# A depthwise convolution taken straight from PSUM, with the gate's products moved behind its taps

## The edit

The convolution reads its input in PSUM. `xc` products of one batch and one half now fill two neighbouring banks, 1,024 tokens. ScalarE multiplies them by the last tap's weight (the token's own), adds the bias and writes `xc`; VectorE adds the three other taps, each over the 1,024 tokens less the shift. The padded buffer goes. The gates (`z`) take the banks that the taps have left: chunks 0 and 1 behind the taps of batch 0, chunks 2 and 3 between and behind the `delta` products of batch 0. VectorE makes the magnitudes of chunks 0 and 1 by masking the sign bit. Silu over `xc`, and so the projections' waits, go by batch.

```diff
+        xc_banks = [[two_banks(CPB * (NH * b + h)) for h in range(NH)] for b in range(B)]
+        z_banks = [two_banks(at) for at in (0, 2, 0, 6)]
...
-                for c in range(NC):
-                    b, q = divmod(c, CPB)
-                    for tap in range(TAPS):
+                for b in range(B):
+                    for back in range(1, TAPS):
                         for h in range(NH):
-                            shifted = xc_pre[:, h, b, q * CH + tap:q * CH + tap + CH]
-                            w = conv_w_sb[:, h, tap:tap + 1]
-                            if tap == 0:
-                                dve.wait_ge(M["xc_pre_ready"], NH * c + h + 1)
-                                step = nc.vector.tensor_scalar(xc[:, h, chunk[c]], shifted, w, conv_b_sb[:, h:h + 1],
-                                                               ALU.mult, ALU.add)
+                            if back == 1:
+                                dve.wait_ge(M["tap_ready"], NH * b + h + 1)
                             else:
-                                dve.wait_ge(M["conv_step"], NH * (TAPS * c + tap - 1) + h + 1)
-                                step = nc.vector.scalar_tensor_tensor(
-                                    out=xc[:, h, chunk[c]], in0=shifted, scalar=w, in1=xc[:, h, chunk[c]],
-                                    op0=ALU.mult, op1=ALU.add)
-                            step.then_inc(M["conv_step"], 1)
+                                dve.wait_ge(M["conv_step"], NH * (PAD * b + back - 2) + h + 1)
+                            rest = xc[:, h, b * L + back:(b + 1) * L]
+                            nc.vector.scalar_tensor_tensor(
+                                out=rest, in0=xc_banks[b][h][:, 0:L - back], scalar=conv_w_sb[:, h, PAD - back:TAPS - back],
+                                in1=rest, op0=ALU.mult, op1=ALU.add).then_inc(M["conv_step"], 1)
...
+                for c in range(CPB):
+                    dve.wait_ge(M["v_psum"], c + 1)
+                    nc.vector.tensor_scalar(soft(c).bitcast(I32), v_banks[c].bitcast(I32), (1 << 31) - 1, None,
+                                            ALU.bitwise_and).then_inc(M["soft_abs_ready"], 1)
...
+                def last_tap(b, h):
+
+                    act.wait_ge(M["xc_psum"], CPB * (NH * b + h + 1))
+                    nc.scalar.activation(xc[:, h, batch[b]], xc_banks[b][h], ACT.Identity, bias=conv_b_sb[:, h:h + 1],
+                                         scale=conv_w_sb[:, h, PAD:TAPS]).then_inc(M["tap_ready"], 1)
...
                 deviation(act, M["norm"], batch_tiles[1], 2)
-                hold(0, NH)
+                for h in range(NH):
+                    last_tap(0, h)
                 act.wait_ge(M["norm"]["shift_ready"], 2)
                 for j in range(HALF, NT):
                     normalise_scalar(M["norm"], x_row, j)
                 evacuate(2)
-                hold(1)
                 evacuate(3)
+                for h in range(NH):
+                    last_tap(1, h)
                 nc.scalar.preload_act_table(ACT.Silu)
+                silu_conv(0, 0)
                 silu_gate(0)
-                hold(2)
-                silu_conv(0)
+                silu_conv(0, 1)
                 silu_gate(1)
-                silu_conv(1)
-                hold(3)
+                ranks(0)
+                ranks(1)
+                silu_conv(1, 0)
                 silu_gate(2)
-                ranks(0)
+                silu_conv(1, 1)
                 silu_gate(3)
-                magnitude(0)
-                silu_conv(2)
-                ranks(1)
-                silu_conv(3)
                 nc.scalar.preload_act_table_set("natural_log_exp_and_others")
                 nc.scalar.activation(A_sb[:], A_sb[:], ACT.Exp).then_inc(M["A_exp"], 1)
                 exponential(0)
                 hold_B(0, B_bank[0])
-                magnitude(1)
                 exponential(1)
...
                 turn_xn(0)
                 turn_xn(1)
-                inner(0)
-                inner(1)
-                gates(0)
+                for h in range(NH):
+                    for c in range(CPB):
+                        inner(c, h)
                 turn_xn(2)
                 turn_xn(3)
-                inner(2)
+                for h in range(NH):
+                    for c in range(CPB, NC):
+                        inner(c, h)
+                gates(0)
                 gates(1)
-                inner(3)
-                gates(2)
-                gates(3)
...
                 project(0)
+                project(1)
                 delta(0)
-                project(1)
+                gates(2)
                 delta(1)
-                pe.wait_ge(M["bc_ready"], CPB)
+                gates(3)
+                pe.wait_ge(M["silu_z_ready"], 3)
                 turn_B(0, B_bank[0])
```

More of the change, by code:

```diff
@@ L181, in macaron_kernel @@
         at_tile = tiles2.bitcast(BF16).rearrange("p (j a t) -> p j a t", a=2, t=SLOT_TILES)
-        xc_pre, _, soft_early = carve(
-            (P, NH, B, PAD + L), (P, (8 + SCALED_RING) * CPB * CH - NH * B * (PAD + L)), (P, CPB, NH, CH))
+        _, soft_early = carve((P, (8 + SCALED_RING) * CPB * CH), (P, CPB, NH, CH))
         proj_sb = xnT[0:BC + 1, :].rearrange("p (c t) -> p c t", c=NC)
@@ L242, in macaron_kernel @@
         M = {n: sem(f"m_{n}") for n in (
-            "A_exp", "neg_A_ready", "pads_clear", "xc_psum", "z_psum", "xc_pre_ready", "silu_z_ready",
+            "A_exp", "neg_A_ready", "pads_clear", "xc_psum", "z_psum", "tap_ready", "silu_z_ready",
             "conv_step", "xc_ready", "proj_psum", "dtxT_dve", "hC_last", "v_psum", "soft_abs_ready", "soft_exp_ready",
@@ L1180, in _ @@
                 pool.wait_ge(M["pads_clear"], 1)
[L1181 to L1185, removed]
+                for b in range(B):
+                    pool.wait_ge(M["z_psum"], CPB * (b + 1))
+                    nc.gpsimd.memset(proj_sb[BC:BC + 1, b * CPB:(b + 1) * CPB, :], 1.0).then_inc(M["pads_clear"], 1)
+                    pool.wait_ge(M["pads_clear"], b + 2)
                 recurrence_gpsimd(pool)
@@ L1198, in _ @@
                 norm_rstd(dve, M["norm"], batch_tiles[1], 2)
-                dve.wait_ge(M["pads_clear"], 2)
-                for c in range(NC):
-                    b, q = divmod(c, CPB)
-                    for tap in range(TAPS):
+                for b in range(B):
+                    for back in range(1, TAPS):
                         for h in range(NH):
-                            shifted = xc_pre[:, h, b, q * CH + tap:q * CH + tap + CH]
-                            w = conv_w_sb[:, h, tap:tap + 1]
-                            if tap == 0:
-                                dve.wait_ge(M["xc_pre_ready"], NH * c + h + 1)
-                                step = nc.vector.tensor_scalar(xc[:, h, chunk[c]], shifted, w, conv_b_sb[:, h:h + 1],
-                                                               ALU.mult, ALU.add)
-                            else:
-                                dve.wait_ge(M["conv_step"], NH * (TAPS * c + tap - 1) + h + 1)
-                                step = nc.vector.scalar_tensor_tensor(
-                                    out=xc[:, h, chunk[c]], in0=shifted, scalar=w, in1=xc[:, h, chunk[c]],
-                                    op0=ALU.mult, op1=ALU.add)
-                            step.then_inc(M["conv_step"], 1)
+                            if back == 1:
+                                dve.wait_ge(M["tap_ready"], NH * b + h + 1)
+                            else:
+                                dve.wait_ge(M["conv_step"], NH * (PAD * b + back - 2) + h + 1)
[3 more added lines that the diff above has]
+                                in1=rest, op0=ALU.mult, op1=ALU.add).then_inc(M["conv_step"], 1)
                 def error(c):
@@ L1284, in silu_gate, with silu_conv @@
                     nc.scalar.activation(silu_z[:, c * GROUP:(c + 1) * GROUP, :].rearrange("p j m -> p (j m)"),
-                                         two_banks(NG + 2 * (c % 2)),
+                                         z_banks[c],
                                          ACT.Silu).then_inc(M["silu_z_ready"], 1)
-                def silu_conv(c):
-                    act.wait_ge(M["conv_step"], NH * TAPS * (c + 1))
-                    nc.scalar.activation(xc[:, :, chunk[c]], xc[:, :, chunk[c]], ACT.Silu).then_inc(M["xc_ready"], 1)
+                def silu_conv(b, h):
+                    act.wait_ge(M["conv_step"], NH * (PAD * (b + 1) - 1) + h + 1)
+                    nc.scalar.activation(xc[:, h, batch[b]], xc[:, h, batch[b]], ACT.Silu).then_inc(M["xc_ready"], 1)
                 def ranks(c):
@@ L1360, in turn_xn, with inner @@
                     last.then_inc(M["norm"]["xnT_psum"], 1)
-                def inner(c):
+                def inner(c, h):
+                    b, q = divmod(c, CPB)
                     pe.wait_ge(M["norm"]["xnT_ready"], c + 1)
[L1365 to L1369, removed]
```

(39 more changed lines are left out.)

## The program it belongs to

```python
xz = x @ W_in                                  # 128 -> 2 x 256
xc, z = jnp.split(xz, 2, axis=-1)
xp = jnp.pad(xc, ((0, 0), (D_CONV - 1, 0), (0, 0)))
xc = sum((xp[:, k:k + Lseq, :] * conv_w[:, k] for k in range(D_CONV))) + conv_b   # 4 taps
xc = jax.nn.silu(xc)
dbl = xc @ W_x
dt_r = dbl[..., :DT_RANK]
Bm = dbl[..., DT_RANK:DT_RANK + D_STATE]
Cm = dbl[..., DT_RANK + D_STATE:]
dt = jax.nn.softplus(dt_r @ W_dt + b_dt)
...                                            # the recurrence over the tokens, from dt, xc, Bm and Cm
y = y * jax.nn.silu(z)
```

## The kernel as it stood

| | |
|---|---|
| median of 3 runs | 454.57 us (454.0 to 455.44) |
| profiled execution | 455.5 us, span 453.8 us, granted TensorE clock 0.939 |
| busy share of the span | TensorE 86%, VectorE 71%, ScalarE 58%, GpSimd 56% |
| convolution on VectorE | 122.15 to 142.4 us of the span |
| first exponential of softplus on ScalarE | 145.03 us |
| first scan on VectorE | 169.80 us |

### One profiled run, no edit

One profiled execution on the slowest core, in us unless ns is written; L12 is line 12 of the kernel. 1 busy time (PEld: TensorE's weight loads), 2 busy tenths in 40 slices (PEclk: granted clock), 3 DMA queues, 4 the chain that ended last, 5 costly groups with the idle time before them and its releaser, 6 DMA issues. The chain is left out here.

```text
span 453.8 us, 8632 instructions
## 1 busy us (share of the span) xinstructions
PE 392.1 (86%) x3044; PEld 360.0 (79%) x3044; DVE 324.1 (71%) x501; ACT 262.5 (58%) x486; POOL 252.9 (56%) x184
## 2 busy tenths in 40 slices
PE   8888999994998868999999799999755887997894
PEld 7887898993763467899988799998755887997794
DVE  4934445451897999999998799999669744454552
ACT  3223334331597979999999599997253213333330
POOL 5063576643001008999999799999600054565633
PEclk9688999997799989999999699999995889999998
DMA  7927781202100483443534433443080311111100
GB/s 219 315 51 224 220 296 37 47 25 81 36 1 7 121 60 71 136 157 118 172 119 154 134 114 123 146 146 105 33 337 1 95 32 31 41 44 44 35 27 28
DMA packets 42731, 47.48 MB, mean 105 GB/s; under 512 B 13313, under 2 KB 34370, under 8 KB 42178
## 3 DMA queue, kind: packets, MB, share of 16 engines
q1 hardware_dynamic: 39746, 40.80, 29.6%
q0 software_dynamic: 2944, 6.13, 5.6%
HBM read 37.38 MB, written 9.54 MB: 103 GB/s over the span
## 5 line engine op out<-in xcount | busy, mean ns | idle before, releaser
L858 POOL TENSOR_TENSOR w_sb<-phase,w_sb 128x1024 f32<-128x1024 f32 x62 | 144.9, 2394 | 38.0 <-DVE phase L934 38.0
L934 DVE TENSOR_TENSOR_SCAN phase<-phase,psum 128x1024 f32<-128x1024 f32 x64 | 142.0, 2270 | 5.3 <-PE psum L1072 5.0
L648 PE MATMUL psum<-phase 128*128 128x128 f32 x736 | 92.5, 280 | 0.3 <-issue 0.3
L648 PEld LDWEIGHTS psum<-phase 128*128 128x128 f32 x736 | 88.8, 197 | 0.4 <-issue 0.4
L376 POOL DMA_INDIRECT phase<-token_rows,token_row x46 | 46.9, 1020 | 70.0 <-DVE token_row L481 56.6
L985 ACT ACTIVATE phase<-dtxT,B_cols 128x256 f32<-128x256 f32 x192 | 80.2, 505 | 3.7 <-PE psum L1072 3.7
L1090 PE MATMUL psum<-ident,w_sb 128*128 128x128 f32 x512 | 69.7, 281 | 7.4 <-DVE silu_z L927 3.5
L995 ACT ACTIVATE phase<-dt,neg_A 128x1024 f32<-128x1024 f32 x64 | 70.2, 1147 | 1.2 <-DVE phase L934 1.2
L1090 PEld LDWEIGHTS psum<-ident,w_sb 128*128 128x128 f32 x512 | 57.9, 143 | 13.4 <-POOL w_sb L858 9.6
L563 ACT ACTIVATE phase<-psum 128x512 f32<-128x512 f32 x46 | 27.4, 596 | 66.1 <-PE psum L648 42.9
L502 DVE TENSOR_TENSOR phase<-phase,psum 128x512 f32<-128x512 f32 x46 | 31.5, 685 | 45.7 <-PE psum L648 32.6
(11 more groups left out here) (171 smaller groups left out, 407.2 us busy)
## 6 DMA issues: line engine op xcount, KB each, us to landing
w_sb<-c_rows SPq DMA_DIRECT2D x32, 512.0 KB, 3.8
w_sb<-ffn_w SPq DMA_DIRECT2D x16, 512.0 KB, 7.9
B_diag<-dt SPq DMA_DIRECT2D x4, 1024.0 KB
phase<-B_diag SPq DMA_DIRECT2D x32, 128.0 KB, 3.7
token_rows<-x_tok SPq DMA_DIRECT2D x8, 264.0 KB, 5.1
w_sb<-ffn_w SPq DMA_DIRECT2D x8, 256.0 KB, 7.8
x_tok<-attn_x SPq DMA_DIRECT2D x4, 256.0 KB, 4.2
x_tok<-x_rows SPq DMA_DIRECT2D x4, 256.0 KB, 3.9
```

The costliest lines, as they stand in the source:

```text
L648: last = nc.tensor.matmul(psum[:, 2 * k + part, c * P:(c + 1) * P], w1_tile[:, t % W1_RING, part * F + c * P:part * F + (c + 1) * P], xsT_ ...
L858: nc.gpsimd.tensor_tensor(hC[:, k % HC_RING, :], H[:, k % H_RING, :], C_sb[:, j % C_RING, :], ALU.mult).then_inc(M["hC_ready"], 1)
L934: nc.vector.tensor_tensor_scan(H[:, k % H_RING, :], dA[:, k % DECAY_RING, :], dBx_bank[k % SLOTS], 0.0, ALU.mult, ALU.add).then_inc(M["sca ...
```

## Expected

VectorE was taken to decide, waiting for ScalarE's exponential; late projection and gates put that 5.9 us later, less a little for the magnitude moved off ScalarE, so about 5.6 us: 460.1 us, between 457.0 and 463.0.

## Measured

The kernel now needs 1.9% more time.

The changed kernel takes 463.52 us (median of 10 runs, 460.14 to 465.98) against 455.22 us (median of 10), a ratio of 1.0188 with a 95% interval of 1.0152 to 1.0224: slower by about 8 us. Medians are over all runs of a comparison, ratios over its fast runs alone; the second trace of the kernel before, read for its stage only, comes from a slow run (458.2 us). The forecast was 460.1 us, between 457.0 and 463.0: the direction came out, the size lies just outside the range.

What follows compares the result with a forecast made beforehand.

Steps and rivals of the forecast that it cites:

- a stage that starts its softplus 5.6 us later: VectorE's dense stretch from the first rounding of the exponential's result, and the recurrence with it, moves by about 5.6 us.
- whatever moves the first exponential moves the end: VectorE works almost without a gap from the first rounding, which waits for ScalarE's exponential (145.03), up to the recurrence.
- The convolution's saving: On VectorE, twelve operations of 1.22 us, about 14.5 us, replace some 20 us; convolution ends near 139 instead of 142.5.
- The gates of chunks 2 and 3, moved behind the first projection: On TensorE, two projections, two deltas and these gates take 10.9 us, to 148.6; Silu, table load and exponential add 2.4.
- The start of the first projection: On TensorE, it starts at 137.8 instead of 135.55 us, behind batch 1's products, taps, table load and three Silu.
- done near 132.3: TensorE's products of batch 1 end near 132.3 us, their taps at 133.4, table load and three Silu at 137.7.
- The normalisations ahead of these products: On ScalarE, eight normalisations behind the second tap of batch 0 start near 125.0 us instead of at 122.80.
- 5.9 us were forecast: ScalarE's first exponential starts near 151.0 us, 5.9 us later than before.
- Four ScalarE copies become four taps: On ScalarE, four copies are replaced by four taps of about the same length.

Runs made afterwards that it cites:

- the second trace of the kernel before: The kernel before, unchanged, run and traced once more to see the spread: ratio 0.9963 (0.9910 to 1.0017) against itself.
- the second trace of the changed kernel: The changed kernel, unaltered, run and traced once more beside the kernel before on one chip: 462.34 us, ratio 1.0177 (1.0114 to 1.0239).

## Review

### Why the direction was right and the time too low

The forecast was 460.1 us, from a stage that starts its softplus 5.6 us later; measured were 463.52 us, about 8 us more than before. Of the 3.4 us between forecast and measurement 0.65 us lie in the kernel before, which took 454.57 us in the three runs that the forecast started from and 455.22 us in the ten of this comparison.

The main cause is one chain between TensorE and ScalarE. Taps by whole batch start the first projection 4.2 us later (27.36 instead of 23.17 us after the stage's first table load, in two traces whose first transposed tokens left PSUM equally late, 7.27 us after that load). Behind it two projections, two deltas and the gates of chunks 2 and 3 run one after the other up to the last Silu, the table load and the first exponential: 13.08 us where the kernel before took 9.48. Together 4.19 + 3.60 = 7.8 us, and the first scan comes 7.7 us later (65.10 instead of 57.42). The other trace of the changed kernel shows 5.7 us from that load, and 6.7 us counted from the first copy of transposed tokens, which came 1.05 us earlier in it.

- **That whatever moves the first exponential moves the end was right.** From the exponential to the first scan VectorE took 24.77 us before and 24.47 and 24.66 us in the two traces of the changed kernel.
- **The convolution's saving was right as busy time, too high at its end, and worth nothing.** Forecast were about 14.5 us for twelve operations, in place of some 20 us; measured were 2 x (1.28 + 6.04) = 14.6 us. Its end was forecast near 139 us, 19.4 us after the first copy of transposed tokens; it came 21.1 and 21.9 us after it, against 22.8 us before. The taps ended at 141.5 us in the changed kernel's span and the exponential started at 152.8: VectorE had next to nothing to do in between. Before, the last Silu over the convolution stood directly ahead of the table load, so an earlier end would have counted there; in the changed kernel the gates stand between.
- **The gates of chunks 2 and 3, moved behind the first projection, were sized right: 13.2 us forecast from projection to exponential, 13.08 measured.** With these gates left out of the changed kernel the 13.08 us became 7.64, and the time fell to 459.2 us, 1.0056 of the kernel before (0.9993 to 1.0118). But with the gates put there alone, in the kernel before with its convolution by chunks, the projection started 19.89 us after the load and the exponential came only 1.2 us later (458.4 us, ratio 1.0034, 0.9976 to 1.0092). The late place is dear only together with the late start: the exponential comes 32.65 and 32.20 us after the load with neither, 33.84 with the late gates alone, 33.12 with the late start alone (the gates left out), and 38.64 and 40.44 with both.
- **The start of the first projection was mis-sized, and this is the step that failed.** It was forecast 2.25 us later, with the products of batch 1 "done near 132.3", at the speed that such products have in the kernel before. Counted from the first copy of transposed tokens, that puts the projection at 18.15 us; it came at 19.34 and 20.09 us, against 15.90 before. The normalisations ahead of these products started as forecast (5.48 us after that copy, forecast 5.35), but the products ran slower: 4.14 us in one trace and 5.24 us in the other, against 3.70 us for the same eight records of batch 0, and 4.08 to 5.24 us in all five traces of kernels with whole-batch taps and the gap unfilled. TensorE waits there for tokens that ScalarE normalises behind its taps, and the gates of chunk 0, which filled this stretch in the kernel before (1.89 us from 123.83 us), now stand behind the products. So TensorE is nearly idle for some 4 us (0.14 and 0.63 us busy in two stretches of 2 us in the second trace, 0.69 and 0.38 us in the first). Then the granted clock is 0.50, that is 1.2 instead of 2.4 GHz: in the second trace in 2 us of these products, in the first from 128 to 130 us, just ahead of them, and 0.72 on average in their first 2 us. The kernel before shows 1.00 from 120 to 142 us of its span, without such a stretch. With small matmuls put into the gap the products took 3.68 us at 1.00, and the projection came 18.47 us after that first copy instead of 20.09. So of the 4.19 us, 2.57 are order, about 0.3 us more than forecast, and 1.62 are clock, which the forecast had left out; in the first trace the clock's part is 0.87 us. The Trainium skill, "TensorE: Matmul & The Clock Gate", section "What's actually happening", describes the low level as the default that activity releases, and tabulates these two levels; the granted clocks of 0.50 and 1.00 agree with them.
- **That the first trace has the exponential 5.99 us later, where 5.9 us were forecast, is luck in part:** there the first copy of transposed tokens came 1.05 us earlier than in the kernel before, ahead of anything that the change touches, and this hid the slower products.
- **Four ScalarE copies become four taps "of about the same length": nearly right.** A tap with weight and bias takes 1.20 us, a copy of the same size 1.02: 0.18 us more for each.
- **The range was too narrow.** Its upper end, 463.0 us, allowed for no change in the granted clock, though the sum rested on matmuls behind a new gap.

Not settled: the share of the clock in a typical run, and how the 8 us divide. The two traces of the changed kernel differ by 1.8 us from the load to the exponential, 1.05 us of it ahead of the first copy of transposed tokens (6.22 and 7.27 us after the load), where both kernels begin at a granted clock of 0.50. From the first scan to the end the two traces of the changed kernel took 282.8 and 285.9 us and the first trace of the kernel before 284.0 us, so single traces do not add up to the 8 us of the medians: the changed kernel's spans are 460.0 and 461.5 us, that of the kernel before is 453.8 us. With the gap filled the half clock came 9 us later, onto the projections (5.37 instead of 3.67 us), and took the gain back: that the clock ahead of the projection costs time in the end is read from the traces and not shown by a faster kernel. Whether both gaps filled at once would keep the 1.6 us was not tried. Nor do the times of the two variants of ScalarE's order (Silu of batch 0 between the taps of batch 1, and normalisations ahead of the second tap) say anything: their intervals are 2.7% wide, and only their traces were used.

### What to carry to other kernels

When one engine is relieved, follow what its consumer waits for last: here a shorter convolution met a Silu that waits for matmuls that the same change had moved behind other matmuls. A larger unit of work (a batch instead of a chunk) saves instructions but releases its consumers later; count the first release, not the sum. And where a new wait opens a gap on TensorE, work the sum out a second time with the matmuls behind it at half clock (here 5.24 instead of 3.70 us).

### What the runs showed of the hardware

- The granted clock fell late: in the second trace of the changed kernel it still shows 1.00 in the nearly idle stretch from 122 to 126 us, and 0.50 from 128 to 130 us, when TensorE is busy again. The work behind the gap paid, not the gap.
- No long gap was needed. With the normalisations put ahead of the second tap, TensorE stood idle for 1.21 and 0.91 us at a time (1.03 and 0.85 us busy in two stretches of 2 us), and the clock still fell to 0.50 from 128 to 130 us; the products took 4.87 us.
- In the one trace with the first gap of TensorE filled (2.39 us of small matmuls, then 0.61 us), the half clock came behind the next gap of 2.07 us; behind that same gap, without the filling, the projections had run at full clock (3.67 us) in both traces of the changed kernel. That the filling moved it there is likely, and shown by no second trace.
- ScalarE took taps and Silu in turn behind a single table load; a tap is an Identity with weight and bias. The Trainium skill, "ScalarE: Activation LUTs", section "Table sets: the hidden batching unit", counts identity among the cheap functions that stand in every set; the trace with the Silu of batch 0 between the taps of batch 1 agrees, with a load at 134.76 us and the rows tap, Silu, tap, Silu from 137.15 to 141.34 us and no load among them.
